# Layer convolution of a hybrid block: token rows with stored and broadcast taps, or turned batches with taps by partition

## The chip, the cores and the metric

The kernel runs on one core of a Trainium2 chip. The metric is device time in microseconds, the median of repeated runs. Five engines work from queues of their own: TensorE (PE: products and transposes, into eight PSUM banks), VectorE (DVE), ScalarE (ACT), GpSimd (POOL) and SyncE (SP), which issues the DMAs. They are ordered by semaphores alone.

## The reference

The input `x` is 8 batches of 512 tokens with 128 channels, float32. Four layers are added to it in turn: a decayed attention, a mixture of four experts (top 2), a state-space convolution, and the mixture again. The convolution treats the axis of the 8 batches as time: its kernel `k` has 8 taps per channel, and output batch i is the sum of `k[d]` times normalised batch i - d, plus D times the input.

```python
    x = x + _L0_attn_a_ref(_layernorm(x), ...)
    x = x + _L0_ffn_ref(_layernorm(x), ...)
    x = x + _L0_attn_b_ref(_layernorm(x), ...)
    x = x + _L0_ffn_ref(_layernorm(x), ...)

    def _L0_attn_b_ref(x, log_dt, log_A_real, A_imag, B, C, D):
        L = x.shape[0]
        k = _ssm_kernel(log_dt, log_A_real, A_imag, B, C, L)
        u = jnp.transpose(x, (1, 2, 0))
        n = 2 * L
        y = jnp.fft.irfft(jnp.fft.rfft(u, n=n) * jnp.fft.rfft(k, n=n), n=n)[..., :L]
        y = y + u * D[None, :, None]
        return jnp.transpose(y, (2, 0, 1))
```

## The kernel before

All of `x` stays in SBUF as `X[:, b]`, a batch of 512 tokens as four tiles of 128 token rows by 128 channels: **token rows**. **Turned** is the other layout, 128 channels in the partitions by 512 tokens.

After the attention (up to about 209 us) come 16 **mixture steps**, one batch each: steps 0 to 7 are the first mixture, 8 to 15 the second. A step has 16 chunks, k = 0 to 15. In a chunk PE does nine products of 128 x 512 (`split_product`, L637: `up`, six into banks 0 to 3, and `down`, three into bank 4 or 5, for the chunk three before). ACT makes `sa` (L969) and `hhi` (L942), DVE makes `hf` (L1220, reads a bank) and `hlo` (L1225, reads two SBUF tiles). At the edges of chunks stand other pieces, placed by the small tables `front_at`, `tail_at`, `gates_at` and `turn_at`, which map a chunk to what is done beside it:

- `turn_gates` at chunk 4 on PE (L631), ACT's copy to `GS` at chunk 5; SP stores it and reads it back to all partitions as `GB` (`gates_out`, L393). DVE multiplies an expert's output by `GB` in `gated` at chunks 9, 12, 15 and 3 of the next step (L1237, L1240).
- `tile_back` at chunk 5 of the next step turns `oacc` through bank 6; DVE adds that to X at chunk 6 (`m_residual`, L1115).
- The normalisation of the next step's batch: DVE statistics at chunk 1, POOL's root (L1358), ACT `m_normed` at chunk 4, PE `tile_T` at 7, ACT at 8, POOL `low_x` (L1486); the gates: POOL `exps` (L1524).

**The convolution** runs beside the first mixture. POOL computes the taps `K` (channels in the partitions, 8 columns; `kernel_powers`). When batch b has left the first mixture, in step b + 1, DVE takes its statistics at chunk 8 (`s_stats`), POOL the root (`s_root`), ACT writes `xns` at chunk 11 (`s_normed`), PE turns it through bank 7 at chunk 14 (`turn`, L679) and ACT copies it to `XT` at chunk 15 (`turned`, L951). In step b + 2 POOL does `push(b)` (L1494): for d = 0 to 7 - b it multiplies `XT` by tap d, one scalar per partition (L1506, L1511), and adds it to `CV[:, b + d]` (L1512), half of it after the root at chunk 1, half after `s_root` and `low_x`. `push(6)` and `push(7)` lie in step 8. A finished `CV[:, b]` goes back to token rows on PE through bank 6 (`convolved`, L691; in steps 7, 8 and 9), and DVE adds it to X (`s_residual`, L1255, through `add_to_x`, L1115). The same bank 6 serves `tile_back`, so both sides wait for each other's additions (`x3_done`, `mix["xd"]`).

## Time and profile before

| | us |
|---|---|
| median of 3 runs (792.56 to 792.91) | 792.66 |
| the profiled execution | 796.66 |
| its span, first to last instruction | 794.8 |
| busy: PE | 740.9 |
| busy: DVE | 622.3 |
| busy: ACT | 480.6 |
| busy: POOL | 371.1 |

How to read the rows below. L numbers are lines of the kernel before. "PE" is the products, "PEld" the loading of weights, which overlaps them. A product of 128 x 512 is shown some 0.4 us long, but such products start 0.23 to 0.24 us apart: the distance between starts is what one costs. In the rows by stretch, "334.01:369.38" is the stretch in us from the span's start, the next number its length, then the busy us of PE, PEld, DVE, ACT and POOL with their instructions, the granted TensorE clock as a share of 2.4 GHz, the DMA share, and GB/s. The stretches are cut at the starts of `turn_gates`, chunk 4 of each step, and a stretch is called by the step in which it begins. In a group, "| 51.3, 1833 | 0.2" is total busy us, mean ns of one, and the engine's idle time before them. In a wait, the instruction ahead of "<-" waited for the one behind it. An idle time of an engine off the critical path costs nothing.

### The profile page before, as it was taken

Reading aid. Unit: us, or ns where it says so; the run is one execution under the profiler, and the core shown is the slowest. Engines: PE = TensorE matmul, PEld = TensorE weight load, DVE = VectorE, ACT = ScalarE, POOL = GpSimd, SP = SyncE. Lnnn points to the kernel's source line nnn. Section 1 sums busy time; section 2 is a strip of 40 time slices with the busy share of each in tenths; the row PEclk is TensorE's granted clock in tenths of the full one; section 3 lists DMA queues with packets and bytes.
Section 4 is the critical chain, followed back from the end, with each engine's and each line's share of the span. In section 5 each row is a group of like instructions: output and inputs, shape, how many; then the busy total and the mean of one; then the engine's idle time right before and its main releaser. Section 6 shows DMA issues by size and latency. Waiting matters only on the chain.

```text
span 794.8 us, 14584 instructions
## 1 busy us (share of the span) xinstructions
PE 740.9 (93%) x4860; PEld 586.6 (74%) x4860; DVE 622.3 (78%) x1372; ACT 480.6 (60%) x949; POOL 371.1 (47%) x358
## 2 busy tenths in 40 slices
PE   5788888988698999999999999999999999999996
PEld 3566777766476787878877787877788788878785
DVE  3357777677687788989898987998787887978776
ACT  3577667665464567666666656565565656555653
POOL 5267777666768426697755636324022120202200
...
DMA packets 15352, 26.63 MB, mean 34 GB/s; under 512 B 2368, under 2 KB 11584, under 8 KB 13120
## 3 DMA queue, kind: packets, MB, share of 16 engines
...
q8 instruction: 32, 0.52, 0.3%
...
## 4 chain that ended last, share of the span: by engine, by line
PE 73%; POOL 12%; ACT 6%; DVE 4%; issue 4%; DMA 0%; ACTq 0%; DVEq 0%; POOLq 0%
PE bank L637 58%; POOL PR L1346 3%; PE bank L518 2%; PE bank L476 2%; PE bank L442 2%; PE bank L449 1%; POOL ST L1351 1%; PE bank L492 1%; ACT PR L843 1%; PE bank L456 1%; DVE hlo L1225 1%; ACT ST L823 1%; POOL rows L1412 1%; DVE hf L1220 1%; PE bank L668 1%
## 5 line engine op out<-in xcount | busy, mean ns | idle before, releaser
L969 ACT ACTIVATE sa<-bank 128x512 f32<-128x512 f32 x256 | 152.6, 596 | 199.5 <-PE bank L637 195.5
L1220 DVE TENSOR_TENSOR hf<-bank,sa 128x512 f32<-128x512 f32 x256 | 176.2, 688 | 88.7 <-PE bank L637 64.2
L1225 DVE TENSOR_TENSOR hlo<-hf,hhi 128x512 fp32r<-128x512 f32 x256 | 182.3, 712 | 0.0
L942 ACT ACTIVATE hhi<-hf 128x512 fp32r<-128x512 f32 x256 | 159.8, 624 | 9.9 <-DVE hf L1220 9.3
L637 PE MATMUL bank<-xhi,W1hi 128*128 128x512 f32 x256 | 109.2, 427 | 12.0 <-POOL xlo L1486 10.3
L1346 POOL TENSOR_TENSOR PR<-PR,CAUS 128x512 f32<-128x512 f32 x64 | 88.3, 1401 | 47.5 <-ACT PR L843 47.5
L637 PE MATMUL bank<-hhi,W2hi 128*128 128x512 f32 x256 | 100.7, 393 | 1.0 <-DVE hlo L1225 1.0
L637 PE MATMUL bank<-xhi,W3hi 128*128 128x512 f32 x256 | 101.3, 396 | 0.2
L637 PE MATMUL bank<-xhi,W1lo 128*128 128x512 f32 x256 | 101.1, 395 | 0.0
L637 PE MATMUL bank<-xhi,W3lo 128*128 128x512 f32 x256 | 101.1, 395 | 0.0
L637 PE MATMUL bank<-xlo,W3hi 128*128 128x512 f32 x256 | 100.8, 394 | 0.0
L1524 POOL TENSOR_TENSOR LE<-EULER,LD 128x16 f32<-128x16 f32 x16 | 48.9, 3059 | 110.9 <-DVE LD L1184 110.9
L637 PE MATMUL bank<-xlo,W1hi 128*128 128x512 f32 x256 | 100.6, 393 | 0.0
L637 PE MATMUL bank<-hlo,W2hi 128*128 128x512 f32 x256 | 100.6, 393 | 0.0
L637 PE MATMUL bank<-hhi,W2lo 128*128 128x512 f32 x256 | 100.3, 392 | 0.0
L637 PEld LDWEIGHTS bank<-xhi,W1hi 128*128 128x128 f32 x256 | 48.3, 189 | 26.7 <-issue 14.1
L1358 POOL TENSOR_TENSOR rstd<-veps,half 128x4 f32<-128x4 f32 x24 | 24.4, 1015 | 80.0 <-DVE veps L1029 79.8
L637 PEld LDWEIGHTS bank<-hhi,W2hi 128*128 128x128 f32 x256 | 48.1, 188 | 12.8 <-DVE hlo L1225 1.9
L637 PEld LDWEIGHTS bank<-xhi,W3hi 128*128 128x128 f32 x256 | 48.2, 188 | 12.0 <-DVE hf L1220 1.3
L637 PEld LDWEIGHTS bank<-xhi,W3lo 128*128 128x128 f32 x256 | 48.3, 189 | 11.2
L637 PEld LDWEIGHTS bank<-xlo,W3hi 128*128 128x128 f32 x256 | 48.2, 188 | 11.2
L637 PEld LDWEIGHTS bank<-xhi,W1lo 128*128 128x128 f32 x256 | 48.2, 188 | 11.1
...
## 6 DMA issues: line engine op xcount, KB each, us to landing
GB<-gate_rows SPq DMA_DIRECT2D x16, 1024.0 KB, 4.7
...
ST<-w SPq DMA_DIRECT2D x2, 1024.0 KB, 8.4
...
RP<-rope SPq DMA_DIRECT2D x1, 1024.0 KB, 5.5
gate_rows<-GS SPq DMA_DIRECT2D x16, 8.0 KB, 1.3
...
```

The costliest lines, as they stand in the source:

```text
L442: mm = pe.matmul(ps[:, 2 * i * C:2 * (i + 1) * C], xaT[m % 2][:, c * P:(c + 1) * P], Wqkg[:, 0:2, :], start=True, stop=True)
L449: pe.matmul(ps[:], Wqkg[:, 2, :], xaT[m % 2][:], start=True, stop=True)\
L476: mm = pe.transpose(ps[:, hg * P:(hg + 1) * P], ST[:, at + hg * P:at + (hg + 1) * P], ID[:])
L518: mm = pe.matmul(bank[4][32 * hg:32 * hg + 32, cs], VE[p][:, c, i, 32 * hg:32 * hg + 32], PR[:, (4 * c + i) % 8, hg, :], start=(c == 0 and ...
L637: mm = pe.matmul(ps[:], w[i][cols], v[j][:], start=(start and a == 0), stop=(stop and a == 2))
L942: nc.scalar.activation(hs[k % 4][0][:], hf[k % 2][:], ACT.Copy)\
L969: nc.scalar.activation(sa[k % 2][:], bank[k % 2][:], ACT.Silu)\
L1220: tt(hf[k % 2][:], bank[2 + k % 2][:], sa[k % 2][:], ALU.mult)\
L1225: tt(hs[k % 4][1][:], hf[k % 2][:], hs[k % 4][0][:].bitcast(F32), ALU.subtract)\
L1346: tt(pr, pr, CAUS[:].to_broadcast([P, HG, P]), ALU.mult).then_inc(p_pool, 1)
L1358: own.link(tt(rs, ve, half[:, 0:NC], ALU.pow))
L1524: tt(LE[:], e16, LD[:], ALU.pow).then_inc(mix["le"], 1)
```

## The change

The convolution no longer turns anything. `xns` becomes a pair of tiles in token rows, and POOL's push reads it directly. Since channels then lie along the row, a tap is a row of 128 values and has to stand in all 128 partitions: SP stores `K` to DRAM (1024 floats, one by one) and reads it back to every partition as `KB` (4 KB each, 512 KB in all), between `gates_out(0)` and `gates_out(1)`. `push` multiplies by `KB[:, d]`, repeated over the four tiles, with `tensor_tensor` where it had `tensor_scalar`. `CV` is in token rows too, so DVE adds it to X from SBUF. PE's `turn` and `convolved`, ACT's `turned`, and the waits on bank 6 and 7 that came with them go away. ACT's `s_normed` waits for `cv_read` at chunk 11, where `turned` did at chunk 15.

```diff
+        k_rows = nc.dram_tensor("k_rows", (B * C,), F32, kind="Internal").ap()
...
-        xns = alloc(ctx, "xns", [P, NC, C])
-        XT = alloc(ctx, "XT", [P, 2, T])
-        CV = alloc(ctx, "CV", [P, B, T])
-        term = [alloc(ctx, f"term{i}", [P, T]) for i in range(2)]
+        xns = [alloc(ctx, f"xns{i}", [P, NC, C]) for i in range(2)]
+        KB = alloc(ctx, "KB", [P, B, C])
+        CV = alloc(ctx, "CV", [P, B, NC, C])
+        term = [alloc(ctx, f"term{i}", [P, NC, C]) for i in range(2)]
...
             gates_out(0, 0)
+            sp.wait_ge(k_ready, 1)
+            sp.dma_start(k_rows.rearrange("(d c) -> c d", c=C), K[:],
+                         allow_slow_non_contiguous=True).then_inc(k_out, 16)
+            sp.wait_ge(k_out, 16)
+            sp.dma_start(KB[:].rearrange("p d c -> p (d c)"), k_rows.partition_broadcast(P))\
+                .then_inc(k_in, 16)
             gates_out(1, 1)
...
-            def turn(b):
-                pe.wait_ge(s_xn, b + 1)
-                pe.wait_ge(mix["lr"], b + 3)
-                for c in range(NC):
-                    mm = pe.transpose(bank[7][:, c * P:(c + 1) * P], xns[:, c, :], ID[:])
-                mm.then_inc(s_T, 1)
-            def convolved(b):
-                pe.wait_ge(cv_done, b + 1)
-                pe.wait_ge(mix["xd"], B - 2 if b < 2 else B - 1 if b < B - 2 else B)
-                if b:
-                    pe.wait_ge(x3_done, b)
-                for c in range(NC):
-                    cs = slice(c * P, (c + 1) * P)
-                    mm = pe.transpose(bank[6][:, cs], CV[:, b, cs], ID[:])
-                mm.then_inc(s_y, 1)
...
-                lambda: mixture_step(B - 1, 1, {
-                    1: lambda: convolved(0), 3: lambda: convolved(1),
-                    5: lambda: pe.wait_ge(x3_done, 2), 8: lambda: convolved(2),
-                    10: lambda: convolved(3), 12: lambda: convolved(4), 14: lambda: convolved(5)},
-                    tail_at(B - 2), front_at(B, 1), turn_at(B - 2)))
+                lambda: mixture_step(B - 1, 1, tail_at(B - 2), front_at(B, 1)))
...
-                mixture_step(B + 1, 1, {1: lambda: convolved(B - 1), 4: lambda: pe.wait_ge(x3_done, B)},
-                             tail_at(B), front_at(B + 2))
+                mixture_step(B + 1, 1, tail_at(B), front_at(B + 2))
...
-            def s_normed(b):
+            def s_normed(b, p):
                 act.wait_ge(s_rs, b + 1)
-
-                act.wait_ge(mix["T"], b + 3)
-                norm_apply(xns, tiles(b), srs, shift[:, 1], s_xn)
+                if begun(b, 2):
+
+                    act.wait_ge(cv_read, b - 1)
+                norm_apply(xns[p], tiles(b), srs, shift[:, 1], s_xn)
...
-            def turned(b, p):
-
-                act.wait_ge(s_T, b + 1)
-                if begun(b, 2):
-
-                    act.wait_ge(cv_read, b - 1)
-                nc.scalar.activation(XT[:, p, :], bank[7][:], ACT.Copy).then_inc(s_xT, 1)
-
...
             def s_residual(b):
-                dve.wait_ge(s_y, b + 1)
-                add_to_x(b, bank[6], x3_done)
+                dve.wait_ge(cv_done, b + 1)
+                add_to_x(b, CV[:, b].rearrange("p c h -> p (c h)"), x3_done)
...
-                    pool.wait_ge(s_xT, b + 1)
+                    pool.wait_ge(s_xn, b + 1)
+                    pool.wait_ge(k_in, 16)
...
-                x_ = XT[:, b % 2, :]
+                x_ = xns[b % 2][:]
                 for d in range(first_, first_ + count):
-                    o, k = CV[:, b + d, :], K[:, d:d + 1]
+                    o, k = CV[:, b + d], KB[:, d:d + 1, :].to_broadcast([P, NC, C])
                     if b == 0:
-                        a = ts(o, x_, k, None, ALU.mult)
+                        a = tt(o, x_, k, ALU.mult)
                     else:
...
-                        own.link(ts(term[d % 2][:], x_, k, None, ALU.mult))
+                        own.link(tt(term[d % 2][:], x_, k, ALU.mult))
                         a = tt(o, o, term[d % 2][:], ALU.add)
```

**PE, end of step 7, chunk 14 to 15**, before (L637 is a product, L691 `convolved(5)`, L679 `turn(6)`):

```order
L637 MATMUL bank<-hhi,W2hi 128x512
L637 MATMUL bank<-hlo,W2hi 128x512
L637 MATMUL bank<-hhi,W2lo 128x512
L691 MATMUL bank<-ID,CV 128x128 x4
L679 MATMUL bank<-ID,xns 128x128 x4
L637 MATMUL bank<-xhi,W1hi 128x512
```

and in the changed kernel, where a product is L644:

```order
L644 MATMUL bank<-hhi,W2hi 128x512
L644 MATMUL bank<-hlo,W2hi 128x512
L644 MATMUL bank<-hhi,W2lo 128x512
L644 MATMUL bank<-xhi,W1hi 128x512
L644 MATMUL bank<-xlo,W1hi 128x512
```

Nothing stands between the last product of a chunk and the first of the next; the same holds at the 14 other places.

**POOL, around the root at chunk 1 of step 3**, before (`LE` is the exponential for the gates of step 3, the next three the root, then the start of `push(1)`):

```order
L1524 TENSOR_TENSOR LE<-EULER,LD 128x16
L1358 TENSOR_TENSOR rstd<-veps,half 128x4
L1359 TENSOR_SCALAR nrs<-rstd 128x4
L1360 TENSOR_TENSOR shift<-mv,nrs 128x4
L1511 TENSOR_SCALAR term<-XT,K 128x512
L1512 TENSOR_TENSOR CV<-CV,term 128x512
```

and in the changed kernel:

```order
L1493 TENSOR_TENSOR LE<-EULER,LD 128x16
L1326 TENSOR_TENSOR rstd<-veps,half 128x4
L1327 TENSOR_SCALAR nrs<-rstd 128x4
L1328 TENSOR_TENSOR shift<-mv,nrs 128x4
L1480 TENSOR_TENSOR term<-xns,KB 128x512
L1481 TENSOR_TENSOR CV<-CV,term 128x512
```

The order on POOL is the same; the multiplication is now a TENSOR_TENSOR.

**SP, between the gates of step 0 and those of step 1**, in the changed kernel (L398 and L401 are `gates_out`):

```order
L398 DMA gate_rows<-GS 16x128
L401 DMA GB<-gate_rows 128x2048
L417 DMA k_rows<-K 128x8x1
L420 DMA KB<-k_rows 128x1024
L398 DMA gate_rows<-GS 16x128
L401 DMA GB<-gate_rows 128x2048
```

Before, the two middle rows were not there. SP now waits for `K`, and then for its store, ahead of the gates of step 1.

## Rows read from the trace of the kernel before

**Rows 1.** The page: busy time of each engine, and the chain by engine.
```profile
PE 740.9 (93%) x4860; PEld 586.6 (74%) x4860; DVE 622.3 (78%) x1372; ACT 480.6 (60%) x949; POOL 371.1 (47%) x358
...
PE 73%; POOL 12%; ACT 6%; DVE 4%; issue 4%; DMA 0%; ACTq 0%; DVEq 0%; POOLq 0%
```

**Rows 2.** Steps 2-5, 7-10: length; PE, PEld, DVE, ACT, POOL busy (instructions); clock.
```profile
298.78:334.01 35.23, 35.23 (x167) 28.36 (x166) 30.84 (x71) 22.74 (x46) 20.17 (x17) 1.00 0.09 31
334.01:369.38 35.37, 35.37 (x167) 28.37 (x166) 31.80 (x70) 22.80 (x45) 29.10 (x22) 1.00 0.08 30
369.38:404.69 35.31, 35.31 (x167) 28.29 (x166) 32.57 (x71) 23.36 (x46) 25.88 (x21) 1.00 0.07 30
404.69:440.17 35.48, 35.48 (x167) 28.29 (x166) 32.49 (x72) 23.31 (x47) 23.20 (x20) 1.00 0.08 30
476.30:514.78 38.48, 37.70 (x184) 29.90 (x183) 32.61 (x83) 23.02 (x46) 19.37 (x18) 1.00 0.08 29
514.78:552.57 37.79, 36.42 (x175) 29.00 (x174) 34.31 (x74) 23.15 (x47) 15.62 (x14) 1.00 0.08 29
552.57:587.53 34.96, 34.96 (x163) 27.98 (x162) 27.70 (x61) 20.67 (x41) 5.67 (x5) 1.00 0.09 31
587.53:622.30 34.77, 34.77 (x163) 27.98 (x162) 28.21 (x62) 20.71 (x41) 5.66 (x5) 1.00 0.08 31
```

**Rows 3.** Timeline (start, length in us), PE, a turn in step 1.
```profile
285.79 0.40 PE L637 MATMUL bank<-hhi,W2lo 128*128 128x512 f32 x1
...
286.69 0.40 PE L637 MATMUL bank<-xlo,W1hi 128*128 128x512 f32 x1
```

**Rows 4.** Waits, weight loads, 440-553 us: total, times, longest.
```profile
PEld bank L691 <- POOL CV L1512: 1.8, 1, 1.8
...
PEld bank L668 <- DVE X L1115: 1.2, 1, 1.2
```

**Rows 5.** Groups by form, the push: busy us, mean ns, idle before.
```profile
L1511 POOL TENSOR_SCALAR term<-XT,K 128x512 f32<-128x512 f32 x28 | 51.3, 1833 | 0.2 <-issue 0.2
...
L1512 POOL TENSOR_TENSOR CV<-CV,term 128x512 f32<-128x512 f32 x28 | 37.4, 1336 | 2.3
```

**Rows 6.** One line, POOL masks: minimum, median, maximum in ns.
```profile
L1346 POOL TENSOR_TENSOR PR<-PR,CAUS x64: 1257/1280/3327, 41.0 to 206.7; 128x512 f32<-128x512 f32 x64
```

**Rows 7.** Timeline of POOL in push 1, step 3.
```profile
334.95 2.01 POOL L1511 TENSOR_SCALAR term<-XT,K 128x512 f32<-128x512 f32 x1
337.04 1.29 POOL L1512 TENSOR_TENSOR CV<-CV,term 128x512 f32<-128x512 f32 x1
```

**Rows 8.** Timeline of DVE, step 3: operations with two SBUF inputs.
```profile
334.10 1.43 DVE L1240 TENSOR_TENSOR oacc<-oacc,otmp 128x512 f32<-128x512 f32 x1
...
336.05 0.68 DVE L1225 TENSOR_TENSOR hlo<-hf,hhi 128x512 fp32r<-128x512 f32 x1
...
337.47 1.42 DVE L1225 TENSOR_TENSOR hlo<-hf,hhi 128x512 fp32r<-128x512 f32 x1
...
357.85 1.20 DVE L1225 TENSOR_TENSOR hlo<-hf,hhi 128x512 fp32r<-128x512 f32 x1
```

**Rows 9.** Timeline of POOL, SP and DVE: K, gates of step 1.
```profile
264.03 0.19 POOL L1475 COPY K<-L 128x7 f32<-128x7 f32 x1
...
268.66 0.32 SPq L397 DMA_DIRECT2D gate_rows<-GS  x1
270.02 0.32 SPq L400 DMA_DIRECT2D GB<-gate_rows  x1
...
276.63 0.69 DVE L1237 TENSOR_TENSOR oacc<-bank,GB 128x512 f32<-128x512 f32 x1
```

**Rows 10.** DMA issues: count, KB each, median us to landing.
```profile
GB<-gate_rows SPq DMA_DIRECT2D x16, 1024.0 KB, 4.7
...
gate_rows<-GS SPq DMA_DIRECT2D x16, 8.0 KB, 1.3
...
DD<-dd SPq DMA_DIRECT2D x1, 0.5 KB, 2.0
```

More of the change, by code:

```diff
@@ L262, in build @@
             sem("gm_ready"), sem("gv_ready"), sem("gr_ready"), sem("og_ready"), sem("x1_done"))
-        k_ready, cv_read, cv_done = sem("k_ready"), sem("cv_read"), sem("cv_done")
-        s_ve, s_rs, s_xn, s_T, s_xT = (
-            sem("s_variance"), sem("s_rstd"), sem("s_normed"), sem("s_T"), sem("s_xT"))
-        s_y, x3_done = sem("s_y"), sem("x3_done")
+        k_ready, k_out, k_in, cv_read, cv_done = (
+            sem("k_ready"), sem("k_out"), sem("k_in"), sem("cv_read"), sem("cv_done"))
+        s_ve, s_rs, s_xn = sem("s_variance"), sem("s_rstd"), sem("s_normed")
+        x3_done = sem("x3_done")
         stored = sem("stored")
@@ L700, in tail_at @@
                         2: lambda: down(g, NCH - 1), 5: lambda: tile_back(g)}
-            def turn_at(b):
-                return {14: lambda: turn(b)}
             def mixture_step(g, p, *others):
@@ L752, in _ @@
                 3: lambda: group_mean(B - 1), 8: lambda: project_out(B - 1)}), first_step,
[L753 to L757 removed]
+                lambda: mixture_step(B - 1, 1, tail_at(B - 2), front_at(B, 1)))
             def second_first():
[L761 to L764 removed]
+                mixture_step(B, 0, tail_at(B - 1), front_at(B + 1))
+                mixture_step(B + 1, 1, tail_at(B), front_at(B + 2))
                 second_step(2, 0)
@@ L1247, in m_residual @@
                 dve.wait_ge(mix["ob"], g + 1)
-                add_to_x(b, bank[6], mix["xd"])
+                add_to_x(b, bank[6][:], mix["xd"])
             def s_stats(b):
```

13 lines of the change are left out of this document (5 added, 8 removed).

## Prediction, made before the changed kernel was run

> **What bounds the kernel now.** I read the page's table of engines and its chain first. TensorE (PE) is busy 93% of the span and holds 73% of the chain that ended last [rows 1]. Then I cut the mixture part into its steps, at the start of the gate turn that PE does once per step at chunk 4, and read the busy time of each engine between those cuts [rows 2]. In each of these stretches the granted clock is 1.00, the 2.4 GHz level, and PE is busy all the time except in steps 7 and 8. A second-pass step, which has no convolution, takes 34.96 or 34.77 us, mean 34.87. Steps 2 to 5 take 35.23 to 35.48, mean 35.35. Step 7 takes 38.48 and step 8 takes 37.79. So whatever is taken out of PE's queue in the first pass comes straight off the end, as long as PE's feeders keep up. The feeder to watch is VectorE (DVE): 32.57 us busy of 35.31 in step 4, 34.31 of 37.79 in step 8 [rows 2].
>
> **PE, removed.** The timeline of PE around one turn [rows 3]: the product ahead of the four transposes starts at 285.79, the second product behind them at 286.69, which is 0.90 us. Two products without transposes between them take 0.47 us there (the records ahead stand 0.23 to 0.24 apart). A group of four transposes so costs PE 0.43 us. The step table says about the same: 35.35 - 34.87 = 0.48 us for a step with one turn. There are 8 turns and 8 convolved groups: 16 x 0.43 = **6.9 us**, all on the path, since PE never idles around them but for the waits of the next part.
>
> **PE's waits, removed.** Steps 7 and 8 hold 5 and 3 of the 16 groups. 38.48 + 37.79 - 2 x 34.87 = 6.5 us over two plain steps; 8 x 0.43 = 3.4 of it is the groups, **3.1 us** is waiting. Two waits name it [rows 4]: 1.8 us for the last `CV`, written by GpSimd (POOL) for `convolved(7)`, and 1.2 us for DVE's addition out of bank 6, which the transposes of `oacc` share with `convolved`. Both reasons go: nothing but `oacc` uses bank 6 afterwards. The last `CV` is then waited for by DVE's `s_residual(7)` at chunk 2 of step 9, about a chunk later than PE asked for it, and it is finished earlier (next part). So PE at most gains 6.9 + 3.1 = 10.0 us.
>
> **ACT, removed.** Eight evacuations `XT<-bank` at some 0.6 us. ScalarE has over 10 us to spare in each step [rows 2]; I count nothing. What moves is its wait for `cv_read(b-1)`, from chunk 15 to chunk 11. The push it waits for is that of the step before, already finished at chunk 15 of that step, so nobody queued behind it (the next `sa`) waits.
>
> **POOL, replaced.** 36 multiplications go from TENSOR_SCALAR (mean 1833 ns for 28 of them) to TENSOR_TENSOR with one operand repeated over the four tiles. The nearest row is the causal mask, the same shape with the same repetition, median 1280 ns; the additions of the push itself take 1336 on average [rows 5, 6]. A pair falls from 3.3 to about 2.7 us, and push 1 with 7 pairs from 23 to 19. POOL has slack in every step, so that alone is worth nothing.
>
> **DVE, the price.** POOL and DVE get in each other's way. In the timeline, POOL's TENSOR_TENSOR of 337.04 to 338.33 overlaps DVE's `hlo` of 337.47, which takes 1.42 us where it usually takes 0.68: it started its work when POOL ended. Under POOL's TENSOR_SCALAR of 334.95, `hlo` at 336.05 takes its plain 0.68 [rows 7, 8]. The operations of DVE that suffer have both inputs in SBUF (`hlo`, and `oacc<-oacc,otmp`); those that read a bank do not. In push 1 five such operations lost 3.0 us behind its 7 additions and one `xlo` (two of them lost 0.74, one 0.89, others 0.52 and 0.13; first and fifth in rows 8), 0.43 us per TENSOR_TENSOR; in push 2 3.1 us behind 6, 0.5 us.
>
> After the change all of a push is TENSOR_TENSOR: 14, 12, 10, 8, 6, 4, 2 of them in pushes 1 to 7, and 8 in push 0. I walked the first half of push 1 through, with 1.29 for POOL, 0.60 from one DVE operation to the next, and neither starting a two-input operation before the other's ended. DVE's losses were 0.4, 0.4, 0.6, 0.6, 0.6, 0, 0.6: 3.2 us for 8, 0.40 each, since after each `hlo` POOL goes first and DVE's `hf`, which reads a bank, covers half of that. I take **0.45 us each**. DVE's idle time in rows 2, less 0.45 for the shorter step, is what can absorb the rise:
> - step 2: 3.9 us idle, rise 8 x 0.45 - 0.8 = 2.8. Fits.
> - step 3: 3.1 idle, rise 7 x 0.43 = 3.0. Just fits.
> - step 4: 2.3 idle, rise 6 x 0.5 = 3.0. 0.7 over.
> - step 5: 2.5 idle, rise 5 x 0.5 = 2.5. Fits. Step 6 has a rise of 1.8 and more room.
> - step 7: 32.6 busy + 2.4 = 35.0 against a step of 34.9, 0.1 over. Step 8: 34.3 + 3 x 0.45 = 35.7, 0.8 over.
>
> Together **1.6 us** back onto the path. PE's queue lets DVE run late by a chunk or so (the banks are double), which may hide even this; unevenness within a step works the other way. `s_residual` now reads `CV` and X, both in SBUF, so it joins the operations that can be blocked; there are 8, counted in the 0.45. The trace has only bounds for the loss per instruction: 0 if DVE's idle moments take it all, 0.7 if every one catches a DVE operation.
>
> On this the Trainium skill speaks (SBUF — State Buffer, Who interferes with whom): a VectorE instruction with two SBUF inputs contends with a GpSimd instruction that reads SBUF, and whoever starts first keeps the shared pair for its whole instruction. The trace agrees for POOL's TENSOR_TENSOR and not for its TENSOR_SCALAR, in whose second half `hlo` ran at full speed [rows 7, 8]. By the rule word for word the change would shorten the time under lock; what that gives is the first rival.
>
> **SP, the added DMAs.** K is complete at 264.2 [rows 9]. The store of K to DRAM (1024 single floats) goes out at once. Nearest rows: 128 single floats (`DD`) landed in 2.0 us, 16 rows of `GS` in 1.3 [rows 10]. Taking the difference as the price of 128 small pieces, 1024 would take 1.3 + 8 x 0.7 = 6.9; lower end 2.0. I take 3. The read of 512 KB follows: half of `GB`, whose 1024 KB land in 4.7. So `KB` is there by about 271 (ends 269.5 and 274.5), and push 0 begins at 297. But SP now stands in `k_ready` and `k_out` ahead of `gates_out(1)`, whose store was issued at 268.66 and whose `GB` landed at 270.02 + 4.7 = 274.7; DVE reads it at 276.63 [rows 9, 10]. With 3 us the store goes out unhindered, queued behind `KB`, and `GB1` lands at some 276: no wait. With 6.9 it lands near 279.4, DVE waits 2.8 us, the operations behind it in its queue (`hf` of chunk 10) with it, and PE loses about 0.8 after what the double banks cover. Counted as 0, kept as 0.8.
>
> **The rivals.**
> - *No rise on DVE.* If POOL's multiplication by a scalar held DVE out as long as its other operations do, 3.0 us of loss in push 1 now comes from 7 x (1.83 + 1.34) = 22 us of POOL work, and would be 2.6 for 14 x 1.31 = 18 us. No step is over: gain 10.0, 782.7. Against it: rows 7 and 8. Chance 0.12.
> - *DVE becomes the bound in part.* Loss 0.50 to 0.60 per instruction: 4 to 8.5 us come back (the next case's working, scaled), the time is 786.7 to 791. Chance 0.21.
> - *DVE becomes the bound, and the kernel is slower.* Each POOL operation catches an `hlo`, 0.7 each. Rises 4.8, 6.8, 5.3, 4.5, 3.3 for steps 2 to 6 against 3.9, 3.1, 2.3, 2.5, 2.8: 8.1 + 2.0 over; steps 7 and 8 with 3.9 and 2.2: 1.6 + 1.6 over. 13.3 - 10.0 = +3.3 us: 796.0. Place: pushes 1 to 3. Between 0.45 (1.6 back) and 0.7 (13.3 back) it decides at 0.63 per instruction. For it: step 4 is at 92% today. Against it: the walk, and five blocked in push 1 with 0.6 mean. Chance 0.08; some 0.05 more falls within 0.2% (1.6 us, about what a measurement of this kernel can tell from no change).
> - *The K transfers come late* (6.9 us or more): 0.8 lost, 785.1. Chance 0.03, or, if POOL had to wait at 297, far more; nothing points to that.
> - *It doesn't do what it says.* PE's rows lose all 64 transposes in the built order and POOL's 36 become TENSOR_TENSOR, so this has no chance of its own.
>
> **How the numbers follow.** Forecast: 10.0 - 1.6 = 8.4 us gained. The profiled execution took 796.66 us (span 794.8), 4.0 above the median of the runs; the change is far from start and end, so it is carried over: 788.3 profiled, **792.7 - 8.4 = 784.3** in the median. Its own range is 782.7 to 786. Chance 0.51. Faster: 0.51 + 0.12 + 0.21 + 0.03 = 0.87, same 0.05, slower 0.08. The range of 8 in 10 reaches from the full gain with a little more (each group 0.48 instead of 0.43: 782.0) to the middle of the partial case, 789.5.
>
> **What would show it.** Steps 2 to 5 of 34.9 us with PE busy throughout; steps 7 and 8 of 35 to 35.7; POOL's new multiplication at 1.28 to 1.4; DVE's `hlo` in step 3 at 0.9 on average against its plain 0.68, and idle time near zero. Wrong would be: PE waiting for `hf` or `hlo` in steps 3 to 5 by more than 3 us together, a multiplication over 1.6, or DVE waiting for `GB` at chunk 9 of step 1.

## The result, and the profile after

| | before | after |
|---|---|---|
| median of 6 runs, us | 792.79 (792.56 to 794.57) | 802.63 (801.46 to 807.65) |
| profiled execution, its span | 796.66, 794.8 | 801.95, 800.1 |
| from the first gate turn (step 0) to the last | 539.05 | 546.15 |

The changed kernel is **slower**, by 1.2%: ratio to the kernel before 1.0122, 95% interval [1.0096, 1.0148]. The forecast was 784.3.

The page of the changed kernel, its engines and its chain:

```profile
PE 738.7 (92%) x4796; PEld 580.2 (73%) x4796; DVE 636.8 (80%) x1372; ACT 478.9 (60%) x941; POOL 368.2 (46%) x358
...
PE 59%; DVE 14%; POOL 10%; ACT 7%; issue 7%; DMA 3%; DVEq 0%; ACTq 0%; SPq 0%; POOLq 0%
```

Against [rows 1] PE's row lost 2.2 us, DVE gained 14.5, and PE's share of the chain fell from 73% to 59%, with DVE's up from 4% to 14%. PE no longer sets the pace alone.

The steps, cut as in [rows 2], from step 1 on:

```profile
261.26:301.72 40.46, 36.75 (x163) 29.02 (x162) 29.39 (x69) 21.71 (x43) 10.99 (x15) 0.96 0.12 40
301.72:337.37 35.65, 35.01 (x164) 27.82 (x162) 32.49 (x71) 22.83 (x44) 18.85 (x17) 1.00 0.08 31
337.37:375.44 38.07, 36.42 (x164) 27.54 (x163) 35.84 (x71) 23.00 (x44) 29.20 (x23) 1.00 0.08 28
375.44:413.28 37.84, 36.14 (x163) 27.49 (x163) 35.51 (x71) 22.89 (x44) 25.77 (x21) 1.00 0.07 28
413.28:449.65 36.37, 35.52 (x162) 27.84 (x163) 33.57 (x71) 22.81 (x44) 22.49 (x19) 1.00 0.08 29
449.65:485.79 36.14, 35.27 (x163) 27.86 (x163) 33.10 (x66) 23.18 (x45) 16.43 (x12) 1.00 0.07 29
485.79:521.64 35.85, 35.69 (x163) 27.62 (x162) 34.63 (x82) 22.29 (x43) 19.15 (x18) 1.00 0.08 30
521.64:557.35 35.71, 35.01 (x164) 27.74 (x163) 34.03 (x72) 22.78 (x44) 15.35 (x14) 1.00 0.08 31
557.35:592.88 35.53, 35.27 (x163) 27.81 (x162) 29.96 (x65) 21.48 (x42) 5.66 (x5) 1.00 0.09 30
```

| step | 0 | 1 | 2 | 3 | 4 | 5 | 6 | 7 | 8 | 9 | 2 to 9 |
|---|---|---|---|---|---|---|---|---|---|---|---|
| before | 38.80 | 37.30 | 35.23 | 35.37 | 35.31 | 35.48 | 36.13 | 38.48 | 37.79 | 34.96 | 288.75 |
| after | 40.33 | 40.46 | 35.65 | 38.07 | 37.84 | 36.37 | 36.14 | 35.85 | 35.71 | 35.53 | 291.16 |

From step 10 on both kernels take the same 34.77 to 34.95. So there are two losses: 4.7 us in steps 0 and 1 together, 2.4 us in steps 2 to 9. Steps 7 and 8 did come down, to 35.85 and 35.71. Steps 3 and 4, where PE was busy throughout before, went up by 2.7 and 2.5.

Steps 0 and 1 have to be taken together. In step 0 PE stands idle for the same 3.4 us in both kernels. In the execution of the kernel before the granted clock stayed at 1.00 after that, and in step 1 PE then had another 1.6 us of idle time, waiting for `sa`. In the execution of the changed kernel the clock fell (0.96 over step 0). e4, further down, is the kernel before with another instruction on POOL; its execution had the lower clock in step 0, 40.37 us, and a step 1 of 35.37 with no idle time. So the plain price of step 1 behind a step 0 of 40.3 is 35.4 us with its turn, and not 37.30.

**Step 1.** PE is idle for 3.7 of its 40.46 us. SP's queue, and what DVE waits for at chunk 9 (timeline, start and length in us):

```profile
261.45 0.37 SPq L417 DMA_DIRECT2D k_rows<-K  x1
271.81 0.32 SPq L420 DMA_DIRECT2D KB<-k_rows  x1
272.17 0.73 SPq L398 DMA_DIRECT2D gate_rows<-GS  x1
275.55 0.32 SPq L401 DMA_DIRECT2D GB<-gate_rows  x1
```

```profile
273.80 0.68 DVE L1193 TENSOR_TENSOR hlo<-hf,hhi 128x512 fp32r<-128x512 f32 x1
279.90 0.69 DVE L1205 TENSOR_TENSOR oacc<-bank,GB 128x512 f32<-128x512 f32 x1 [5.42 <-DMA GB<-gate_rows]
280.81 0.69 DVE L1188 TENSOR_TENSOR hf<-bank,sa 128x512 f32<-128x512 f32 x1 [0.23 <-DVE oacc L1205]
```

The store of `K` is in flight from 261.45 to 271.8 (10.3 us to its landing); only then does the read of `KB` go out. The gates' store comes at 272.17 where [rows 9] have 268.66 (step 1 begins at 261.26 here and 261.48 there), the read of `GB` at 275.55 against 270.02, and DVE stands still for 5.4 us ahead of `oacc<-bank,GB`.

**Steps 2 to 9.** From the waits of the stretch 261 to 600 us (total, times, longest), those of PE and its weight loads for DVE, and DVE's for the DMA:

```profile
PEld bank L675 <- DVE oacc L1208: 7.6, 7, 1.2
...
DVE oacc L1205 <- DMA GB<-gate_rows: 5.4, 1, 5.4
PE bank L675 <- DVE oacc L1208: 4.5, 7, 0.7
...
PE bank L644 <- DVE oacc L1205: 3.7, 1, 3.7
PEld bank L644 <- DVE hlo L1193: 3.4, 8, 0.6
PEld bank L644 <- DVE hf L1188: 3.4, 8, 0.7
...
PEld bank L638 <- DVE G L1179: 2.5, 4, 1.0
```

L675 are the transposes of `oacc` at chunk 5, L638 those of the gates `G` at chunk 4. The 3.7 and the 5.4 us belong to step 1, the others to steps 2 to 9. A load that waits need not stop PE by as much, since it overlaps the products: PE's idle time in steps 2 to 9 is 6.8 us. Before, [rows 4] had two waits, one of 1.8 and one of 1.2 us, and from 299 to 588 us no load waited for `hlo` or `hf`. What makes DVE late is seen in its groups and POOL's between 290 and 600 us (total busy, mean ns):

```profile
L1481 POOL TENSOR_TENSOR CV<-CV,term 128x512 f32<-128x512 f32 x28 | 44.0, 1573 | 2.2
L1480 POOL TENSOR_TENSOR term<-xns,KB 128x512 f32<-128x512 f32 x28 | 43.8, 1565 | 0.0
...
L1475 POOL TENSOR_TENSOR CV<-xns,KB 128x512 f32<-128x512 f32 x8 | 12.4, 1581 | 0.0
```

```profile
L1193 DVE TENSOR_TENSOR hlo<-hf,hhi 128x512 fp32r<-128x512 f32 x138 | 111.8, 810 | 0.0
...
L1208 DVE TENSOR_TENSOR oacc<-oacc,otmp 128x512 f32<-128x512 f32 x26 | 22.1, 851 | 0.9
...
L1179 DVE TENSOR_TENSOR G<-pm,smr 128x16 f32<-128x16 f32 x9 | 7.4, 820 | 0.3
...
L1146 DVE TENSOR_TENSOR GT<-LG 128x64 f32<-128x64 f32 x8 | 3.7, 466 | 0.0
```

and in the timeline around the gate turn of step 3 (at 337.37) and behind it, POOL first, then DVE:

```profile
335.96 1.29 POOL L1480 TENSOR_TENSOR term<-xns,KB 128x512 f32<-128x512 f32 x1
337.34 1.29 POOL L1481 TENSOR_TENSOR CV<-CV,term 128x512 f32<-128x512 f32 x1
...
360.24 1.75 POOL L1480 TENSOR_TENSOR term<-xns,KB 128x512 f32<-128x512 f32 x1
362.07 1.62 POOL L1481 TENSOR_TENSOR CV<-CV,term 128x512 f32<-128x512 f32 x1
```

```profile
335.96 1.33 DVE L1179 TENSOR_TENSOR G<-pm,smr 128x16 f32<-128x16 f32 x1
...
337.81 1.36 DVE L1193 TENSOR_TENSOR hlo<-hf,hhi 128x512 fp32r<-128x512 f32 x1
...
361.43 1.10 DVE L1193 TENSOR_TENSOR hlo<-hf,hhi 128x512 fp32r<-128x512 f32 x1
...
362.54 1.23 DVE L1146 TENSOR_TENSOR GT<-LG 128x64 f32<-128x64 f32 x1
```

`hlo` at 337.81 lasts 1.36 us instead of 0.68: it gets going when POOL's addition ends at 338.63. That was foreseen. Not foreseen: `G`, 16 elements wide and 0.19 us long otherwise, takes 1.33 us when POOL's multiplication starts with it at 335.96, and `GT` at 362.54 takes 1.23 instead of 0.21, behind POOL's addition of 362.07; `hlo` at 361.43 loses 0.42 behind the multiplication of 360.24. Over the stretch `G` has a mean of 820 ns. And the reverse: POOL's multiplication takes 1.28 us at its shortest and 1.57 in the mean. The one that starts at 338.59, inside the `hlo` of 337.81 to 339.17, takes 1.74.

### The profile page after: what moved, and what is told of

It is laid out like the page before. It is cut to its first block, busy times and chain, and to the rows that moved or that the text cites. A ratio compares the mean times of both kernels' runs of the same rounds, so it can differ in the third digit from the quotient of the medians.

```text
span 800.1 us, 14425 instructions
## 1 busy us (share of the span) xinstructions
PE 738.7 (92%) x4796; PEld 580.2 (73%) x4796; DVE 636.8 (80%) x1372; ACT 478.9 (60%) x941; POOL 368.2 (46%) x358
## 4 chain that ended last, share of the span: by engine, by line
PE 59%; DVE 14%; POOL 10%; ACT 7%; issue 7%; DMA 3%; DVEq 0%; ACTq 0%; SPq 0%; POOLq 0%
PE bank L644 45%; DVE hlo L1193 5%; POOL PR L1314 3%; DVE hf L1188 3%; PE bank L525 2%; PE bank L483 2%; PE bank L449 2%; DVE otmp L1205 1%; DMA k_rows<-K 1%; POOL ST L1319 1%; PE bank L499 1%; PE bank L456 1%; ACT PR L818 1%; PE bank L463 1%; DVE oacc L1208 1%
## 5 line engine op out<-in xcount | busy, mean ns | idle before, releaser
L1193 DVE TENSOR_TENSOR hlo<-hf,hhi 128x512 fp32r<-128x512 f32 x256 | 192.4, 752 | 0.0
L644 PE MATMUL bank<-xhi,W1hi 128*128 128x512 f32 x256 | 108.8, 425 | 10.3 <-POOL xlo L1454 10.3
L644 PE MATMUL bank<-hhi,W2hi 128*128 128x512 f32 x256 | 101.9, 398 | 5.3 <-DVE oacc L1205 3.7
L644 PE MATMUL bank<-xhi,W3hi 128*128 128x512 f32 x256 | 102.4, 400 | 0.9 <-DVE hf L1188 0.6
L644 PE MATMUL bank<-xhi,W1lo 128*128 128x512 f32 x256 | 101.5, 396 | 0.0
L644 PE MATMUL bank<-xhi,W3lo 128*128 128x512 f32 x256 | 101.3, 396 | 0.0
L644 PE MATMUL bank<-xlo,W3hi 128*128 128x512 f32 x256 | 101.2, 395 | 0.0
L644 PE MATMUL bank<-xlo,W1hi 128*128 128x512 f32 x256 | 101.1, 395 | 0.0
L644 PE MATMUL bank<-hlo,W2hi 128*128 128x512 f32 x256 | 100.9, 394 | 0.0
L644 PE MATMUL bank<-hhi,W2lo 128*128 128x512 f32 x256 | 100.6, 393 | 0.0
L644 PEld LDWEIGHTS bank<-xhi,W1hi 128*128 128x128 f32 x256 | 48.6, 190 | 25.1 <-issue 14.4
L644 PEld LDWEIGHTS bank<-hhi,W2hi 128*128 128x128 f32 x256 | 48.2, 188 | 20.9 <-DVE hlo L1193 5.3
L644 PEld LDWEIGHTS bank<-xhi,W3hi 128*128 128x128 f32 x256 | 48.5, 189 | 15.3 <-DVE hf L1188 4.5
L644 PEld LDWEIGHTS bank<-xhi,W3lo 128*128 128x128 f32 x256 | 48.6, 190 | 11.3
L644 PEld LDWEIGHTS bank<-xhi,W1lo 128*128 128x128 f32 x256 | 48.5, 189 | 11.2
L644 PEld LDWEIGHTS bank<-xlo,W3hi 128*128 128x128 f32 x256 | 48.5, 190 | 10.8
```

What stands on the lines that cost most here:

```text
L644: mm = pe.matmul(ps[:], w[i][cols], v[j][:], start=(start and a == 0), stop=(stop and a == 2))
L1193: tt(hs[k % 4][1][:], hf[k % 2][:], hs[k % 4][0][:].bitcast(F32), ALU.subtract)\
```

## The experiments

All ratios are to the kernel before, timed beside each run on the same chip; its medians there were 794.2 to 794.5. Steps are the lengths between gate turns in each profiled execution. "Plain" is 34.87 us, a step without convolution.

### e1: the gates first

```diff
             gates_out(0, 0)
+            gates_out(1, 1)
             sp.wait_ge(k_ready, 1)
...
-            gates_out(1, 1)
```

> The changed kernel with one edit: SP stores and reads back the taps behind the gates of step 1 and not ahead of them. Theory A (the 10.3 us store of K held up the gates, DVE waited 5.4 us for GB and PE 3.7 us): step 1, gate turn to gate turn, falls from 40.46 to about 37 us, DVE's wait for the DMA is gone, and the time falls by 3.2 to 3.7 us, to about 799. Rival B (DVE had that wait to spare and is late in step 1 for another reason, such as its own backlog): under 1 us, about 802. Under both, steps 3 and 4 stay at 37 to 38 us.

Measured: 795.21, ratio 1.0001 [0.9978, 1.0024]. SP's queue:

```profile
268.71 0.32 SPq L398 DMA_DIRECT2D gate_rows<-GS  x1
270.07 0.32 SPq L401 DMA_DIRECT2D GB<-gate_rows  x1
270.44 0.43 SPq L418 DMA_DIRECT2D k_rows<-K  x1
283.55 0.32 SPq L421 DMA_DIRECT2D KB<-k_rows  x1
```

The gates leave 3.9 us behind the gate turn of step 1 (268.71 and 264.78), where the changed kernel needs 10.9. Step 1 takes 34.94 instead of 40.46, with PE busy throughout: **5.5 us** come back, where 3.2 to 3.7 were expected: the idle time counted there is 3.7, and the lower clock behind it went as well. The late `KB` (283.6 and a landing) disturbs nobody, as POOL needs it around 300. The store itself takes 13.1 us here, with the 1024 KB read of `GB` in flight beside it. This execution lost 1.1 us to the changed kernel's in step 0 (41.38, clock 0.92), before the edit has any effect. Steps 2 to 9 stay at 289.93, against 291.16 in the changed kernel.

### e2: taps by scalar, in token rows

```diff
-                    o, k = CV[:, b + d], KB[:, d:d + 1, :].to_broadcast([P, NC, C])
+                    o, k = CV[:, b + d], K[:, d:d + 1]
...
-                        own.link(tt(term[d % 2][:], x_, k, ALU.mult))
+                        own.link(ts(term[d % 2][:], x_, k, None, ALU.mult))
```

> The changed kernel with POOL's 36 multiplications back to TENSOR_SCALAR by one value per partition. In token rows that is the tap of another channel, so the convolution is left wrong; the amount of work, the tiles, the waits and the K transfers are those of the changed kernel. Theory A (POOL's TENSOR_TENSOR keeps DVE's operations with two SBUF inputs out, and that is what stretches steps 2 to 9 by 12 us over 34.9): steps 3 and 4 fall from 38 to 34.9 to 35.2 us, the multiplication takes 1.6 to 2.0 us again, and the time falls by 9 to 12 us to 791 to 794. Rival B (the stretch comes from the layout: DVE's additions of CV out of SBUF, or ACT's earlier wait, or the missing transposes only moved PE's waiting): steps 3 and 4 stay above 37 us, the time within 2 us of 802.6.

Measured: 794.63, ratio 0.9988 [0.9959, 1.0016]. Step 1 stays bad (40.81), as its transfers are those of the changed kernel. Steps 2 to 9: 34.77 34.94 35.30 35.52 34.75 35.80 35.63 34.95, together 281.66, which is **9.5 us** less than in the changed kernel. The groups between 290 and 600 us:

```profile
L1480 POOL TENSOR_SCALAR term<-xns,K 128x512 f32<-128x512 f32 x28 | 51.4, 1837 | 0.0
L1481 POOL TENSOR_TENSOR CV<-CV,term 128x512 f32<-128x512 f32 x28 | 37.1, 1324 | 2.3
```

```profile
L1193 DVE TENSOR_TENSOR hlo<-hf,hhi 128x512 fp32r<-128x512 f32 x142 | 105.7, 744 | 0.0
...
L1179 DVE TENSOR_TENSOR G<-pm,smr 128x16 f32<-128x16 f32 x9 | 1.7, 190 | 0.3
```

POOL's multiplication is longer (1.84 against 1.57 us), and yet `hlo` falls to 744 ns and `G` to 190. PE's waits for `oacc` fall from 4.5 to 1.4 us, those for `G` go. So the 36 instructions are the cause of these 9.5 us. Whether by their kind or by the row they read, this run can't tell; e4 and e7 take that up. What is left of waits tells where the time went: PE's loads wait 2.9 us for `oacc` (7.6 in the changed kernel), 0.5 for `hlo` (3.4), 0.8 for `hf` (3.4) and none for `G` (2.5), and PE is idle for 1.5 us in steps 2 to 9 instead of 6.8. Of the loads' extra waiting, 12.7 us, 7.2 are for `oacc` and `G`, 5.5 for `hlo` and `hf`.

POOL's TENSOR_SCALAR doesn't let DVE through from its start. POOL first, then the `hlo` that begins inside it, twice:

```profile
340.42 2.01 POOL L1480 TENSOR_SCALAR term<-xns,K 128x512 f32<-128x512 f32 x1
341.52 0.68 DVE L1193 TENSOR_TENSOR hlo<-hf,hhi 128x512 fp32r<-128x512 f32 x1
...
483.75 1.57 POOL L1480 TENSOR_SCALAR term<-xns,K 128x512 f32<-128x512 f32 x1
483.92 1.06 DVE L1193 TENSOR_TENSOR hlo<-hf,hhi 128x512 fp32r<-128x512 f32 x1
```

The first starts 1.10 us in and takes its plain 0.68. The second starts 0.17 us in and takes 1.06, and yet ends 0.34 us before POOL does; behind a TENSOR_TENSOR it would have ended some 0.55 after. The one in between that starts 0.57 us in (393.39) takes 0.68. So what a TENSOR_SCALAR holds is about its first half us (an estimate from these starts).

### e3: both

e1 and e2 in one kernel.

> Both edits together: the taps' transfers behind the gates of step 1, and TENSOR_SCALAR for the multiplications (with the tap of another channel, so the convolution is left wrong). This is the gain of the removed transposes and waits without the two costs. If the two costs are all there is: 10.0 us under the kernel before, 782.8 us, with steps 2 to 9 at 34.8 to 35.0. If there is a third cost that neither edit takes away, it lands above 786.

Measured: 786.57, ratio 0.9900 [0.9867, 0.9932]. Steps 1 to 9: 34.92, then 281.68. The two causes add up. With both gone 782.8 was expected, from steps of 34.8 to 35.0, but steps 4, 5, 7 and 8 take 35.3 to 35.8; some of PE's waits for DVE stay (1.4 us for `oacc`). What the change removes is worth 288.75 - 281.68 = 7.1 us in steps 2 to 9, and some 0.4 in step 1 (34.92 against 35.37 in e4, where both follow a step 0 of 40.4). 7.5 of the 7.9 by the medians.

### e4: only POOL's instruction, in the kernel before

```diff
-                    o, k = CV[:, b + d, :], K[:, d:d + 1]
+                    o, k = CV[:, b + d, :], K[:, d:d + 1].to_broadcast([P, T])
...
-                        own.link(ts(term[d % 2][:], x_, k, None, ALU.mult))
+                        own.link(tt(term[d % 2][:], x_, k, ALU.mult))
```

> The kernel before with one edit: POOL multiplies by the tap, repeated along the row, with TENSOR_TENSOR in place of TENSOR_SCALAR. Nothing else of the change is in it, and the result is the same. Theory A (port lock on DVE): POOL's pair gets shorter, the operations of DVE with two SBUF inputs lose more, and steps 3 and 4 grow from 35.4 to 38 us or a little more since PE's transposes are still there; the time rises by 8 to 14 us, to 801 to 807. Rival B (the layout or the transfers are to blame): 792 to 794, since POOL only gets faster.

Measured: 797.38, ratio 1.0047 [1.0023, 1.0070]. Steps 3 and 4 go from 35.37 and 35.31 to 36.44 each, steps 2 to 9 together from 288.75 to 291.82: **3.1 us** (3.8 more in steps 2 to 6, and 0.75 less in step 8, where POOL's shorter pairs finish the last `CV` earlier). The same cause without any other part of the change, but a third of e2's 9.5, and well under the 8 to 14 us expected. A possible part of the reason stands in POOL's groups: with one element per partition repeated, the multiplication takes 1.34 us in the mean, with a row of 128 taps 1.57.

```profile
L1511 POOL TENSOR_TENSOR term<-XT,K 128x512 f32<-128x512 f32 x28 | 37.5, 1340 | 0.2 <-issue 0.2
```

### e5: the changed kernel again

No edit.

> The changed kernel once more, beside the next ones. e1 took 7.4 us off its median, where the stretches of the two profiled executions explain 5.5 us (step 1 at 34.94 in place of 40.46). If the rest is drift between sessions, the changed kernel lands here 5 to 6 us above the kernel with the gates first, at about 1.007 to 1.009 of the kernel before; if the transfer of K costs more than step 1 shows, at 1.012 as in the first measurement.

Measured: 800.14 (799.15 to 806.23), ratio 1.0056 [1.0030, 1.0081]. Its steps are those of the first trace to 0.1 us. The sign stands; the size doesn't stand as well, since the two intervals, 1.0096 to 1.0148 and this, don't meet. Both kernels scatter ahead of step 0, where they do the same: in the traces of this case the first gate turn falls anywhere from 218.9 (e4) to 224.6 us (e5). The steps, with 7.1 us between the kernels, are the better measure.

### e6: the store of K packed, the taps then strided

```diff
-        KB = alloc(ctx, "KB", [P, B, C])
+        KB = alloc(ctx, "KB", [P, C, B])
...
-            sp.dma_start(k_rows.rearrange("(d c) -> c d", c=C), K[:],
-                         allow_slow_non_contiguous=True).then_inc(k_out, 16)
+            sp.dma_start(k_rows.rearrange("(c d) -> c d", d=B), K[:]).then_inc(k_out, 16)
...
-                    o, k = CV[:, b + d], KB[:, d:d + 1, :].to_broadcast([P, NC, C])
+                    o, k = CV[:, b + d], KB[:, :, d].unsqueeze(1).to_broadcast([P, NC, C])
```

> The changed kernel with K stored as it lies, 8 taps in a row of 32 bytes per channel, so that the store has 128 pieces in place of 1024 single floats; the taps are read back in that order and POOL picks tap d with a stride of 8 floats. The transfers stay ahead of the gates. Theory A (the price is one of the number of pieces: 128 landed in 2.0 us, 1024 in 10.3): the store lands in about 2 us, DVE does not wait for GB, step 1 is 34.9 to 35.4 us and the time that of the kernel with the gates first. Rival B (a store of floats to DRAM is slow as such, or SP's wait in that place costs it anyway): DVE still waits for GB by 2 us or more. If the strided row is slower to read for POOL, its multiplications rise above 1.29 us and steps 3 and 4 above 38.

Measured: 808.29, ratio 1.0140 [1.0081, 1.0199]. The store, 128 rows of 32 bytes, is down after 1.4 us where 1024 single floats took 10.3, and steps 0 and 1 cost nothing (38.78 and 36.87; before 38.80 and 37.30, with a turn). But POOL reads every eighth float:

```profile
L1479 POOL TENSOR_TENSOR term<-xns,KB 128x512 f32<-128x512 f32 x28 | 55.3, 1976 | 0.0
```

1976 ns against 1565, and steps 2 to 9 take 300.8 us against 291.2. With the same count of instructions, 0.41 us more on each of 28 (0.43 on the other 8) costs the end 9.7 us. So the price is not one of the number of instructions alone: a longer TENSOR_TENSOR costs more, as each holds DVE for its length.

### e7: the taps one element wide, on e1

```diff
-                    o, k = CV[:, b + d], KB[:, d:d + 1, :].to_broadcast([P, NC, C])
+                    o, k = CV[:, b + d], KB[:, d:d + 1, 0:1].to_broadcast([P, NC, C])
```

> The kernel with the gates first (e1), where POOL's TENSOR_TENSOR multiplies by the first channel's tap repeated over the whole tile, so the convolution is left wrong. In the kernel before, an operand repeated from one element made the same instruction take 1.04 us (e4) in place of 1.29. Question: why did TENSOR_TENSOR cost 9.5 us in token rows and 3.0 in the kernel before? Theory A (length of the instruction, since DVE waits for its end): multiplications of 1.04 us, steps 3 and 4 at 36.5 to 37 in place of 38.0 and 37.1 to 37.8, the time 2 to 4 us under e1. Rival B (it is the shorter step without transposes that leaves DVE no idle time, whatever the length): within 1 us of e1.

Measured: 790.5, ratio 0.9934 [0.9909, 0.9959]. POOL's multiplication has a mean of 1348 ns (shortest 1037, against 1278 in the changed kernel), and steps 2 to 9 take 285.34: 4.6 us less than e1, 3.7 more than e3. So of the 8.3 us between e1 and e3, 4.6 go with a repeated row being slower to read than a repeated element, 3.7 with TENSOR_TENSOR in place of TENSOR_SCALAR. The second figure is near e4's 3.1.

### e8: fewer per step

A kernel that computes what is asked. All eight `xns` are kept, and POOL builds one `CV` after the other, 2 5 7 7 7 8 7 7 8 6 instructions in steps 2 to 11, in place of 14, 12 and 10 in steps 3, 4 and 5. DVE adds `CV(b)` in step 7 + b.

```diff
-        xns = [alloc(ctx, f"xns{i}", [P, NC, C]) for i in range(2)]
+        xns = alloc(ctx, "xns", [P, B, NC, C])
...
+            todo = [(b, d) for b in range(B) for d in range(b, -1, -1)]
+            def pull(n, most):
+                while todo and most > 0:
+                    b, d = todo[0]
+                    if b - d + 2 > n:
+                        break
...
+                    o, x_, k = CV[:, b], xns[:, b - d], KB[:, d:d + 1, :].to_broadcast([P, NC, C])
...
-                if n > 1:
-                    push(n - 2, left - left // 2)
+                pull(n, HALF)
```

> A version meant to beat both, with the right result. Gates first as in e1; the normalised batches are all kept, and POOL works output by output (batch b is the sum over d of tap d times batch b - d) with at most 8 TENSOR_TENSOR per step in steps 2 to 11, where the push had up to 14 in step 3; DVE adds output b at chunk 0 of step 7 + b, where the second mixture needs it, in place of eight additions in steps 7 to 9. Theory A (DVE is full in steps 2 to 5 and 7 to 9 and has over 6 us idle per step afterwards, so spreading the same 64 instructions hides them): all steps 34.8 to 35.3 us, the time 11 to 13 us under e1 and about 10 under the kernel before, 783 to 786. Rival B (each TENSOR_TENSOR costs PE about 0.15 us wherever it stands, 9.5 us over 64): no better than e1 by more than 2 us.

Measured: 790.1, ratio 0.9943 [0.9915, 0.9970]. Steps 3 to 6 take 35.76 35.74 36.35 36.15, where e1 has 38.05 37.10 35.83 36.16. From the first gate turn to the last it is 534.44 us, 4.6 less than before's 539.05. It is faster than both kernels, but 783 to 786 was expected: steps 5 and 6 are no better than in e1.

### e9 and e11: late, and e8 again

e9 gives `pull` a number for each half of each step: 1 1 3 4 1 instructions in steps 2 to 6, then 7 8 9 9 7 8 6. e11 is e8's kernel.

> As e8 (every normalised batch kept, GpSimd builds one convolved batch after the other), but with fewer of its instructions in steps 2 to 6, whose VectorE is fullest: 1, 1, 3, 4, 1 of them and then 7, 8, 9, 9, 7, 8, 6 in steps 7 to 13 (64 in all, as before). Theory (each TENSOR_TENSOR of GpSimd costs VectorE about half a us, and this costs the end only where VectorE has no idle time left to give): steps 2 to 6 fall from e8's 35.23, 35.76, 35.74, 36.35, 36.15 to 34.9 to 35.5, 2.5 to 3.5 us together, and steps 7 to 13 rise by at most 0.3 each, since a second-pass step has more VectorE time to spare: time 1 to 3 us under e8's, some 788. Rival (the convolution costs by its number of instructions, wherever they stand): the 64 cost the same elsewhere, steps 7 to 13 rise by what steps 2 to 6 fall, and the time is that of e8.

> The kernel of e8 once more, unchanged, beside e9 on the same chip: its steps as in e8 (5 to 6 over 36), its time 2 to 6 us under before's. If it stands at or under e9's time, the even spread of GpSimd's instructions is as good as the late one.

Measured: e9 789.1, ratio 0.9939 [0.9922, 0.9957]; e11 789.48, 0.9938 [0.9914, 0.9961]. They are equal, and the theory that the late spread would gain 1 to 3 us fell:

| steps | 2 to 6 | 7 to 13 | 2 to 13 |
|---|---|---|---|
| e11 | 179.3 | 245.2 | 424.5 |
| e9 | 175.2 | 249.7 | 424.9 |
| e12 (below) | 174.2 | 249.8 | 424.0 |
| plain steps | 174.4 | 244.1 | 418.4 |

What e9 saves in steps 2 to 6, steps 7 to 13 lose, though DVE has 3.2 to 4.0 us idle in the lost ones (steps 11 to 13):

```profile
611.73:648.34 36.61, 35.67 (x163) 27.81 (x163) 33.41 (x63) 21.18 (x40) 15.64 (x13) 1.00 0.08 30
648.34:684.63 36.29, 35.41 (x163) 27.81 (x163) 32.57 (x63) 21.14 (x40) 17.93 (x14) 1.00 0.07 30
684.63:720.99 36.36, 35.49 (x164) 27.89 (x163) 32.33 (x64) 21.39 (x41) 13.12 (x10) 1.00 0.08 29
```

### e10: only the transfers, in the kernel before

```diff
             gates_out(0, 0)
+            sp.wait_ge(k_ready, 1)
+            sp.dma_start(k_rows.rearrange("(d c) -> c d", c=C), K[:],
+                         allow_slow_non_contiguous=True).then_inc(k_out, 16)
+            sp.wait_ge(k_out, 16)
+            sp.dma_start(KB[:].rearrange("p d c -> p (d c)"), k_rows.partition_broadcast(P))\
+                .then_inc(k_in, 16)
             gates_out(1, 1)
```

> The kernel before with one thing added: the store of K, the wait for it and the read of KB stand in SyncE's queue ahead of gates_out(1), as in the changed kernel; nobody reads KB. The output stays that of before. Theory (the transfers alone cost the changed kernel's step 1 its 5.5 us over e1's): step 1 grows from some 35.4 to 39 to 41, PE waits for bank and VectorE for GB as in the changed kernel, steps 2 to 9 stay as in before, and the time is 3.5 to 5.5 us over before's, ratio 1.0045 to 1.007. Rival (the loss in step 1 needs the rest of the change, such as GpSimd's or ScalarE's new order around it): step 1 grows by less than 2 us and the ratio is under 1.0025.

Measured: 801.42 (798.11 to 806.28), ratio 1.0095 [1.0064, 1.0126]. Steps 2 to 9 are those of before (288.8). Steps 1 and 2:

```profile
260.82:303.43 42.61, 38.41 (x167) 30.32 (x166) 29.49 (x71) 22.86 (x46) 11.00 (x15) 0.92 0.12 38
303.43:338.67 35.24, 35.24 (x168) 28.37 (x166) 30.84 (x71) 22.75 (x46) 20.19 (x17) 1.00 0.09 31
```

42.61 us, with PE idle for 4.2 and the granted clock at 0.92. In e4, after the same step 0, step 1 took 35.37: the transfers alone cost **7.2 us**, more than I expected of them (3.5 to 5.5) and more than the 5.5 in the changed kernel. Idle time explains 4.2; the rest goes with the clock, PE's busy time being 38.41 against 35.37. From 280.5 to 286.5 us, right behind the wait, the granted clock is 0.50, which is the 1.2 GHz level; in the changed kernel it is 0.56 from 280.9 to 283.9 and 0.87 in the next 3 us.

### e12: all behind `xlo`

As e9, but with all of POOL's instructions behind its `xlo`, away from the transposes of `oacc`: 1 1 3 4 5 in steps 2 to 6, 7 7 8 7 7 8 6 in steps 7 to 13.

> As e9, but GpSimd's 64 instructions all stand behind its xlo (chunks 7 to 13 of a step), none right behind the root at chunk 2: 1, 1, 3, 4, 5, 7, 7, 8, 7, 7, 8, 6 of them in steps 2 to 13. In e9 steps 11, 12 and 13 took 36.61, 36.29 and 36.36 with only 7, 8 and 6 of them, and PE waited 2.2 us there for VectorE's addition to oacc ahead of the transposes of oacc at chunk 5, which stand right behind the first group of four. Theory (what a GpSimd instruction costs goes by its place: dear where it runs ahead of the one wait of PE that has no second buffer, nearly free in the second half of a step): steps 7 to 13 take 34.8 to 35.3 each, 2.5 to 4.5 us less together than e9's 249.7, and the time is some 785. Rival (it goes by their number alone): steps 2 to 13 hold the same 64 and take as long together as in e9, time 789. If the exponential for the gates behind them comes too late, steps 7 to 13 grow at the gate turn instead, with a wait of GpSimd's LE on nothing and of VectorE on LE.

Measured: 788.82, ratio 0.9933 [0.991, 0.9957]. Half right. PE's wait for `oacc` goes (none over 0.3 us by the weight loads, where e9 had 1.2), and 14 instructions in steps 2 to 6 cost nothing at all: 174.2 for plain 174.4. But steps 7 to 13 take 249.8, as in e9, and PE now waits for `hlo` (1.9 us) there. The wait moved from `oacc`, which has one buffer, to `hlo`, and nothing was gained by it; 785 was expected. Three spreads of the same 64 instructions end within 0.9 us of each other.

## Why the prediction was wrong, point by point

**PE, removed, and its waits: 10.0 us predicted.** Right in kind. If steps 2 to 9 had all been plain, they would have taken 278.96, 9.8 less than before; that is what there was to gain, and the prediction's figure for these steps is 9.6 (one of the 16 groups lies in step 1). With TENSOR_SCALAR kept (e3) only 7.1 of it arrives, since PE then waits for DVE in steps 4, 5, 7 and 8 (its loads 2.9 us for `oacc`, 1.3 for `hf` and `hlo`). These 2.7 us, given back even without the new instruction, were not in my sum.

**POOL, replaced.** I took the causal mask's 1.28 us and a pair of 2.7. At its shortest the multiplication does take 1.28. In the push it takes 1.57 in the mean, as POOL waits for DVE too (the 1.74 us at 338.59 above), and a pair takes 3.1. "Wrong would be a multiplication over 1.6": it stayed under by a hair.

**DVE, the price: 1.6 us back predicted, 12.2 came (291.16 - 278.96).** This is the step that failed, and not at its first half. The loss of DVE's time was not underrated: DVE's busy time in steps 2 to 6 rose by 1.7, 4.0, 2.9, 1.1 and 1.0 us, where I had 2.8, 3.0, 3.0, 2.5 and 1.8, 10.7 together against 13.1. What failed is the next sentence, that **DVE's idle time can absorb the rise**. In step 5 the rise was 1.1 against 2.5 to spare, and the step still took 1.5 us over plain. In steps 3 and 4 DVE sat idle for 2.2 and 2.3 us while the steps ran 3.2 and 3.0 over. I had asked whether DVE had enough time in a step. I should have asked, operation by operation, who waits for it. PE stood idle for 6.8 us in steps 2 to 9: 4.5 for `oacc` (7 times) and 1.2 for `G`, which have one buffer each and PE right behind them. Its weight loads waited 7.6 us for `oacc`, 2.5 for `G`, and also 3.4 each for `hlo` and `hf`, the operands of the products themselves. That a single buffer is what makes a wait dear is not shown by this: e12 took the waits for `oacc` away, and waits for `hlo` and `hf` took their place. And the small operations with two SBUF inputs, `G` and `GT`, which I did not count at all, can lose over 1 us each when caught; `G` is waited for by PE.

In numbers: e2 puts the 36 new instructions at 9.5 us of those 12.2. That is 0.26 us of end time for each, in a kernel where I had allowed 1.6 / 36 = 0.04. A slip in that sum is small beside this: step 7 had 2.4 us of rise with no working for it, where its 3 instructions at 0.45 make 1.35 and nothing over.

**SP, the added DMAs: 0 predicted, 0.8 kept, 5.5 came.** Nearest rows gave 2.0 to 6.9 us for the store, and I took 3. It took 10.3. The upper end scaled the difference between two stores by eight; 128 single floats landing in 2.0 us did not tell the price of 1024. `K` was even ready earlier than I had it (the store went out at 261.45, not 264.2), and still the gates were held up. The mechanism was the one described (DVE waits for `GB`, PE behind it), but my "PE loses 0.8 of 2.8 after what the double banks cover" had to be 3.7 of 5.4, and the clock, at 0.96 in this stretch, took more. e1 and e10 show it from both sides.

**The profiled execution.** I carried 4.0 us of difference between profile and median over to the changed kernel. Its profiled execution lies 0.7 below its median: that difference belonged to one execution, and not to the kernel.

**The rivals.** "No rise on DVE" needed a TENSOR_SCALAR that locks as TENSOR_TENSOR does; e2 against the changed kernel excludes it. The Trainium skill (SBUF — State Buffer, Who interferes with whom) says that the engine that starts first keeps the shared pair for its whole instruction. For TENSOR_TENSOR the trace of the changed kernel agrees: `hlo` at 337.81 above ends 0.54 us after POOL's end, and so do the other `hlo` and `oacc` operations between 290 and 600 us that begin inside one, by 0.54 to 0.56, unless it is in its last 0.1 us. For POOL's TENSOR_SCALAR it does not, beyond the start: in e2 `hlo` at 341.52 takes its plain 0.68 inside a multiplication of 340.42 to 342.43. By the rule word for word e2 would be no better than the changed kernel; it is 9.5 us better in steps 2 to 9. "DVE becomes the bound, and the kernel is slower", at 0.08, was right in its outcome and not in its reason: it wanted DVE's time in steps 2 to 6 to rise by 24.7 us, and it rose by 10.7. Its point of decision, 0.63 us lost per instruction, was wrong, because it was reckoned from DVE's idle time too. "The K transfers come late" had 0.03 and 785.1: it alone turned out worth 5.5 us, and with it the sum is

| us | predicted | measured |
|---|---|---|
| removed from PE, steps 2 to 9 | -10.0 (all steps) | -9.8 |
| given back by DVE, old kind of instruction | 0 | +2.7 |
| given back by the 36 new instructions | +1.6 | +9.5 |
| transfers, steps 0 and 1 | 0 | +4.7 |
| together | -8.4 | +7.1 |

The -9.8 is the length over plain steps, which the next two rows partly take back; it was not measured by itself. The 4.7 is 5.5, less 0.45 for the turn removed from step 1, less 0.36 by which before's steps 0 and 1 were longer than e4's, which do the same.

**What stays open.** Why e4 costs 3.1 and e2 to the changed kernel 9.5 is put down to the repeated row for 4.6 of it (e7); 1.2 is the difference between e1 and the changed kernel in steps 2 to 9, and the rest was not separated. e7's other 3.7 us go with kind and length together (1.35 us there, 1.84 with TENSOR_SCALAR), and kind alone was not separated. What decides whether a loss of DVE's reaches PE was not found: that three spreads of POOL's instructions cost the same 6 us is measured, not explained. How far the time between the medians (9.8 us at first, 5.6 in e5) is more or less than the 7.1 of the steps was not traced.
